# Neighbour lists from one search for the first eight ones of an adjacency row

**Trace summary.** How to read it: one execution, slowest core, us unless ns; L and a number is a source line. 1 busy time by engine, 2 the same in 40 slices (tenths; PEclk the granted TensorE clock), 3 DMA queues, 4 the chain that set the end, 5 groups by cost and what they waited for, 6 DMA issues and landing times. The chain is left out here.

```text
span 312.3 us, 3324 instructions; the slowest of 8 cores (303.8 to 312.3 us)
## 1 busy us (share of the span) xinstructions
PE 183.2 (59%) x935; PEld 85.1 (27%) x935; DVE 188.3 (60%) x307; ACT 84.9 (27%) x138; POOL 175.7 (56%) x185
## 2 busy tenths in 40 slices
PE   0058898696931000550648886639988759873272
PEld 0023444253520000220214332224433324341120
DVE  0578989999981631700717493368949278745204
ACT  0653258744531000200010130023514052434100
POOL 6198058869972877777747006606778909311032
PEclk9995979699985555596596999757999969977568
DMA  5799939996563899778988987950758500000001
GB/s 152 222 325 317 303 131 273 327 306 219 190 194 111 250 110 101 84 87 172 145 183 170 172 163 151 179 138 5 163 137 151 123 2 0 0 0 2 6 7 67
DMA packets 15420, 45.61 MB, mean 146 GB/s; under 512 B 2352, under 2 KB 2720, under 8 KB 14240
## 3 DMA queue, kind: packets, MB, share of 16 engines
q0 software_dynamic: 7680, 29.54, 45.3%
q1 hardware_dynamic: 7712, 15.76, 15.9%
HBM read 40.31 MB, written 4.98 MB: 145 GB/s over the span
## 5 line engine op out<-in xcount | busy, mean ns | idle before, releaser
L1160 PE MATMUL pacc<-room,idf 128*128 128x512 f32 x134 | 75.1, 698 | 50.6 <-DVE room L963 50.3
L782 POOL DMA_INDIRECT room<-table,edge_nodes x71 | 73.7, 1039 | 21.6 <-issue 21.3
L1160 PEld LDWEIGHTS pacc<-room,idf 128*128 128x128 f32 x134 | 28.0, 223 | 85.7 <-issue 84.8
L963 DVE TENSOR_TENSOR room<-room,el 128x512 f32<-128x512 f32 x65 | 42.6, 681 | 0.0
L928 DVE TENSOR_TENSOR es<-room,s 128x128 f32<-128x128 f32 (+1 forms) x9 | 3.5, 385 | 59.4 <-DMA room<-table,edge_nodes 59.4
L580 PE MATMUL psq<-wh,xh 128*128 128x512 f16 x64 | 27.7, 432 | 19.3 <-DVE xl L452 19.2
L800 POOL TENSOR_TENSOR ve<-mv,consts 128x1 f32<-128x1 f32 x8 | 3.3, 410 | 52.0 <-DVE mv L1018 52.0
L580 PE MATMUL psq<-wl,xh 128*128 128x512 f16 x64 | 27.7, 433 | 0.0
L580 PE MATMUL psq<-wh,xl 128*128 128x512 f16 x64 | 27.5, 430 | 0.0
L336 POOL TENSOR_TENSOR room<-room 128x2048 f32<-128x2048 f32 x4 | 20.0, 5002 | 2.9 <-DMA room<-adj,idx 2.0
L1186 PE MATMUL pm<-w_outh,h_t 128*128 128x512 f16 x64 | 21.5, 397 | 0.0
(11 more groups left out here) (183 smaller groups left out, 348.6 us busy)
## 6 DMA issues: line engine op xcount, KB each, us to landing
room<-x_t SPq DMA_DIRECT2D x3, 1024.0 KB, 13.2
table<-staged SPq DMA_DIRECT2D x8, 272.0 KB, 9.5
table<-picks SPq DMA_DIRECT2D x8, 272.0 KB, 6.0
room<-adj SPq DMA_DIRECT2D x2, 1024.0 KB, 15.1
room<-table,edge_nodes POOLq DMA_INDIRECT x71, 17.2
wf<-w_seq SPq DMA_DIRECT2D x1, 1024.0 KB, 7.8
xr<-x_t SPq DMA_DIRECT2D x1, 1024.0 KB, 21.3
wf<-w_gcn SPq DMA_DIRECT2D x1, 1024.0 KB, 7.5
```

Of the source, the lines that this page charges most:

```text
L782: nc.gpsimd.indirect_dma_start(nodes[:, n % BUFFERS, k, :], None, io["table"], bass.IndirectOffsetOnAxis(ap=lists.edges[:, ORDER[n], k:k + ...
L963: nc.vector.tensor_tensor(at, at, spread(el[:, n % 2, k, :][:, :, None], [P, H, DH]), ALU.mult).then_inc(weighed, 1)
L1160: last = nc.tensor.matmul(bank(n)[:], kept.idf[:], nodes[:, n % BUFFERS, k, 2 * H:TABLE], start=(k == 0), stop=(ORDER[n] == LONG and k == ...
```

**Timings so far.**

- time, median of 3 runs: 312.92 us (310.97 to 313.2)
- the profiled execution, slowest core (core 4): 312.3 us span
- spans of the 8 cores: 303.8 to 312.3 us
- busy: PE, DVE, ACT, POOL: 183.2, 188.3, 84.9, 175.7 us
- GpSimd multiplication by node numbers (L336), 4 tiles: 20.0 us
- VectorE multiplication by node numbers (L471), 4 tiles: 12.5 us
- VectorE eight largest (L479), 8 tiles: 18.0 us
- issue of table fetches (L782) on GpSimd, 71: 73.7 us

**Task.**

```python
seq = (x @ W_seq).reshape(N, H, DH)                     # N = 2048, H = 16, DH = 32
score1 = jnp.einsum('nhd,d->hn', seq, a1)
score2 = jnp.einsum('nhd,d->hn', seq, a2)
scores = leaky_relu(score1[:, :, None] + score2[:, None, :], 0.2)
scores = scores + (1.0 - adj)[None, :, :] * -65500.0
attn = softmax(scores, axis=-1)
hidden = jnp.einsum('hij,jhd->ihd', attn, seq).reshape(N, 512)
x1 = layernorm(x + elu(hidden @ W_out + b_out))
out = layernorm(x1 + (adj @ (x1 @ weight) + bias))
```

**Change tried.** The multiplications by node number go, on both engines. The search is one `max_index` on VectorE for eight ones in the row itself; eight ones are kept behind the 2048 elements of each row buffer, so that a missing neighbour gives an index of 2048 or more. Tests and list values follow from that (the list is now ascending, a missing neighbour still fetches node 0). The two code buffers are freed, so there are four row buffers in place of three. GpSimd now issues all row fetches, then all column fetches, with no arithmetic between them. In `find_long` the first two VectorE passes become one, which waits for the fetched row.

```diff
-CODED = [0, 1, 4, 7]
+ROW = N + K
-ROWS = 3
+ROWS = 4
+LONG_ROW = 2
...
             def fetch_edges(t):
                 if t >= ROWS:
                     pool.wait_ge(degreed, t - ROWS + 1)
-                    if t - ROWS in CODED:
-                        pool.wait_ge(coded_by_dve, CODED.index(t - ROWS) + 1)
-                    else:
-                        pool.wait_ge(coded, others.index(t - ROWS) + 1)
+                    pool.wait_ge(searched, t - ROWS + 1)
...
-            def encode(t):
-
-                pool.wait_ge(edges_in[t % ROWS], 16 * ((t - OT) // ROWS + 1))
-                pool.wait_ge(topped, t - 1)
-                pool.wait_ge(consts_ready, 6)
-                nc.gpsimd.tensor_tensor(code[t % 2], rows[t % ROWS], node1, ALU.mult).then_inc(coded, 1)
...
             pool.wait_ge(idx_ready, 2)
-            for t in range(OT, OT + ROWS):
+            for t in range(OT, RT):
                 fetch_edges(t)
             pool.wait_ge(wa_step, KC)
-            for t in range(OT, OT + ROWS):
-                fetch_columns(t)
-            for j, t in enumerate(others):
-                encode(t)
-                if OT + ROWS + j < RT:
-                    fetch_edges(OT + ROWS + j)
-            for t in range(OT + ROWS, RT):
+            for t in range(OT, RT):
                 fetch_columns(t)
...
-            def encode(t):
+            def search(t):
                 if t < OT:
                     dve.wait_ge(own_edges_in[t], 16)
                 else:
                     dve.wait_ge(edges_in[t % ROWS], 16 * ((t - OT) // ROWS + 1))
-                    dve.wait_ge(topped, t - 1)
-                nc.vector.tensor_tensor(code[t % 2], rows[t % ROWS], node1, ALU.mult).then_inc(coded_by_dve, 1)
-
-            def highest(t):
...
-                nc.vector.max(top[:, t, :], code[t % 2]).then_inc(topped, 1)
+                nc.vector.max_index(found[:, t, :], lists.eight_ones[:], lists.rows_ended[t % ROWS]).then_inc(searched, 1)
...
-            highest(0)
-            highest(1)
             w2_low(1)
             x_low(2)
-            highest(2)
-            encode(4)
-            highest(3)
-            highest(4)
+            search(2)
+            search(3)
             x_low(3)
-            highest(5)
+            search(4)
+            search(5)
             w2_low(0)
-            encode(7)
-            highest(6)
-            highest(7)
-
-            dve.wait_ge(topped, RT)
-            nc.vector.tensor_scalar(lists.is_edge[:, 0:RT], top[:], 0.0, None, ALU.is_gt)
-            nc.vector.tensor_scalar(lists.edges[:, 0:RT], top[:], -1.0, 0.0, ALU.add, ALU.max)
+            search(6)
+            search(7)
+
+            dve.wait_ge(searched, RT)
+            nc.vector.tensor_scalar(lists.is_edge[:, 0:RT], found[:], float(N), None, ALU.is_lt)
+            nc.vector.scalar_tensor_tensor(lists.edges[:, 0:RT], found[:], float(N), found[:], ALU.is_lt, ALU.mult)
...
             def find_long():
-                nc.vector.scalar_tensor_tensor(code[0], node1, lists.long_least[:], node1, ALU.is_lt,
-                                               ALU.mult).then_inc(numbered, 1)
-                dve.wait_ge(numbered, 1)
                 dve.wait_ge(lists.long_edges_in, 16)
-                nc.vector.tensor_tensor(code[1], lists.rows[LONG % ROWS], code[0], ALU.mult).then_inc(long_coded, 1)
-                dve.wait_ge(long_coded, 1)
-                nc.vector.max(top2[:], code[1]).then_inc(long_topped, 1)
+                nc.vector.scalar_tensor_tensor(lists.rest, lists.node, lists.long_last[:], lists.rows[LONG_ROW],
+                                               ALU.is_gt, ALU.mult).then_inc(long_masked, 1)
+                dve.wait_ge(long_masked, 1)
+                nc.vector.max_index(found2[:], lists.eight_ones[:], lists.rest_ended).then_inc(long_searched, 1)
```

More of the change, by code:

```diff
@@ L115, in __init__ @@
         self.idx_s1 = r.sb("idx_s1", [P, SETS], u32)
-        self.long_least = r.sb("long_least", [P, 1], fp32)
+        self.long_last = r.sb("long_last", [P, 1], fp32)
+        self.eight_ones = r.sb("eight_ones", [P, K], fp32)
         self.verdict = r.sb("verdict", [P, 3], fp32)
@@ L129, in __init__ @@
         features, held = KC * 2 * CB, BUFFERS * K * TABLE
-        room = r.sb("room", [P, max(held, features + (ROWS + 3) * N)], fp32)
+        room = r.sb("room", [P, max(held, features + (ROWS + 1) * ROW + N)], fp32)
         self.nodes = room[:, 0:held].rearrange("p (u k c) -> p u k c", u=BUFFERS, k=K)
@@ L133, in __init__ @@
         self.xs = [xs[:, 0], xs[:, 1], xs[:, 0], self.xr[:, OT:OT + KC]]
[L134 to L137, removed]
+        edges = room[:, features:features + (ROWS + 1) * ROW].rearrange("p (u n) -> p u n", n=ROW)
+        self.rows = [edges[:, u, 0:N] for u in range(ROWS)]
+        self.rows_ended = [edges[:, u] for u in range(ROWS)]
+        self.row_ends = edges[:, :, N:ROW]
+        self.rest = edges[:, ROWS, 0:N]
+        self.rest_ended = edges[:, ROWS]
+        self.node = room[:, features + (ROWS + 1) * ROW:features + (ROWS + 1) * ROW + N]
 def prepare(nc, kept, lists, io):
@@ L145, in prepare @@
         sc = kept.sc
-        xs, rows, code, node1, idx = lists.xs, lists.rows, lists.code, lists.node1, lists.idx
+        xs, rows, idx = lists.xs, lists.rows, lists.idx
         RC = (RT - OT) * P
@@ L178, in prepare @@
         degree = sb("degree", [P, RT], fp32)
-        top = sb("top", [P, RT, K], fp32)
+        found = sb("found", [P, RT, K], u32)
         is_long = sb("is_long", [P, RT], fp32)
@@ L230, in prepare @@
         degreed = sem("degreed")
-        coded_by_dve = sem("coded_by_dve")
-        coded = sem("coded")
-        topped = sem("topped")
+        searched = sem("searched")
         long_step = sem("long_step")
@@ L289, in _ @@
             nc.gpsimd.memset(listed[:, 0:OT], 1.0).then_inc(filled, 1)
+            nc.gpsimd.memset(lists.row_ends, 1.0).then_inc(filled, 1)
+            nc.gpsimd.memset(lists.eight_ones[:], 1.0).then_inc(filled, 1)
             for m in (flag16[:, OTHER:OTHER + 1], sofar[:, 0:1], long16[:, RT:RT + 1], long_sofar[:, 0:1]):
                 nc.gpsimd.memset(m, 0.0).then_inc(filled, 1)
-            pool.wait_ge(filled, 12)
+            pool.wait_ge(filled, 14)
             nc.gpsimd.affine_select(out=before[:], in_=before[:], compare_op=ALU.is_gt, fill=0.0, base=0,
@@ L302, in _ @@
                                         pattern=[[-1, P]], channel_multiplier=1).then_inc(consts_ready, 1)
-            nc.gpsimd.iota(node1, pattern=[[1, N]], base=1, channel_multiplier=0,
+            nc.gpsimd.iota(lists.node, pattern=[[1, N]], base=0, channel_multiplier=0,
                            allow_small_or_imprecise_dtypes=True).then_inc(consts_ready, 1)
@@ L315, in _ @@
                                             spread(av[:, a:a + 1, :], [P, H, DH]), ALU.mult).then_inc(multiplied, 1)
-            others = [t for t in range(RT) if t not in CODED]
             def fetch_edges(t):
@@ L485, in _ @@
             x_low(0)
-            dve.wait_ge(consts_ready, 6)
+            dve.wait_ge(filled, 14)
             for t in range(OT):
-                encode(t)
+                search(t)
             dve.wait_ge(seen_counted, 1)
@@ L492, in _ @@
             dve.wait_ge(flag_step, 1)
-            dve.wait_ge(filled, 12)
+            dve.wait_ge(filled, 14)
             nc.vector.tensor_copy(flag16[:, 0:OTHER], flag[:]).then_inc(flag_step, 1)
@@ L525, in _ @@
                                            ALU.subtract).then_inc(wa_split, 1)
-            highest(0)
-            highest(1)
             w2_low(1)
             x_low(2)
-            highest(2)
-            encode(4)
-            highest(3)
-            highest(4)
+            search(2)
+            search(3)
             x_low(3)
-            highest(5)
+            search(4)
+            search(5)
             w2_low(0)
-            encode(7)
-            highest(6)
-            highest(7)
-            dve.wait_ge(topped, RT)
-            nc.vector.tensor_scalar(lists.is_edge[:, 0:RT], top[:], 0.0, None, ALU.is_gt)
-            nc.vector.tensor_scalar(lists.edges[:, 0:RT], top[:], -1.0, 0.0, ALU.add, ALU.max)
-            nc.vector.tensor_copy(long_data[:, :, 1], top[:, :, K - 1]).then_inc(long_step, 1)
+            search(6)
[3 more added lines that the diff above has]
+            nc.vector.scalar_tensor_tensor(lists.edges[:, 0:RT], found[:], float(N), found[:], ALU.is_lt, ALU.mult)
+            nc.vector.tensor_scalar(long_data[:, :, 1], found[:, :, K - 1], -1.0, float(N), ALU.mult,
+                                    ALU.add).then_inc(long_step, 1)
             dve.wait_ge(degreed, RT)
@@ L565, in _ @@
             nc.vector.tensor_scalar(lists.idx_s1[:, LONG:LONG + 1], long_at[:, 0:1], float(TABLE // H), None, ALU.mult)
-            nc.vector.tensor_copy(lists.long_least[:], long_at[:, 1:2])
+            nc.vector.tensor_scalar(lists.long_last[:], long_at[:, 1:2], -1.0, float(N), ALU.mult, ALU.add)
```

(27 more changed lines are left out.)

**Estimate beforehand.** The prediction took the first stage, ending when the last table tile is written, to bound the gain: about 1 us (block 2), 3 us (block 3) and 3 us (last tile), about 7 us off, giving 306 us, between 302 and 310.5.

**Effect.** Run time went down by 3.2%.

The changed kernel took 301.71 us (median of 6 runs; 312.42 us before, beside them): 0.968 of the time before, 95% interval 0.963 to 0.974, so about 10 us less. The forecast was 306 us, 7 us less, between 302 and 310.5 us. Some executions of any kernel are over 1.5% above the fastest one, or have one die over 1% longer than the other at a lower granted clock (three of these six, the profiled one of 300.95 us among them), and the ratios and the times of the experiments leave those out; the changed kernel's median is then 302.0 us.

What follows compares the result with a forecast made beforehand.

Steps and rivals of the forecast that it cites:

- Price of the search for eight ones: On VectorE, the search was priced as MAX8, one pass over a row, 2.28 us; no profile row showed it.
- The way to the slow side: Search makes eight passes, about 18 us a tile, delaying the listing some 30 us: about 400 us; chance of slower 0.05.
- Block 2: First stage: gains little, about 1 us, because its projections also wait for ScalarE, which is held by row counts.
- the sum: About 7 us off the first stage; work saved on GpSimd and VectorE beyond that lies off the path.
- The wait ahead of block 3: First stage: last low halves of x ready near 62 us, so TensorE no longer waits before block 3: about 3 us.
- The last tile: End of first stage: columns arrive before they are needed, so the last table tile is staged about 3 us sooner again.
- VectorE's saved time: The change removes 12.5 us of VectorE work; what is saved beyond the sum lies off the path.
- The second stage: After the last table tile: should only shift, its first lists still waiting 11.78 us on DMA, issues and transfers unchanged.

**Why the prediction was right in direction and short in size.**

The prediction held that the first stage bounds the gain, that the second only shifts, and that about 7 us come off: 306 us, between 302 and 310.5. Measured: 301.7 us against 312.4, about 10 us less, at the lower edge of that range.

The main cause is GpSimd's queue in the first stage. Without its four multiplications it issued the last fetch of that stage at 75.7 us in place of 93.4 us (mean of the cores), adjacency rows and columns (`al`, of which ScalarE makes from_own) came before ScalarE asked for them, and the stage ended at 87.6 us in place of 98.6 us. Two runs show it from both sides. With only GpSimd's multiplications put back in their old places between the fetches the kernel took 307.6 us, and the second stage started 6.5 us later. With no arithmetic put back anywhere, but GpSimd's last six fetches held until the last tile was scored, the second stage started 3.6 us later, although the last tile was staged 2 us sooner; the time was 304.1 us, which alone is not clear of the noise.

Point by point:

- Price of the search for eight ones: one pass over a row, forecast at 2.28 us from the search for the eight largest. It took 2.295 us. The way to the slow side, eight passes for eight needles, did not happen.
- Block 2 was to gain about 1 us, since its projections also wait for ScalarE. Tile 8, its first, was staged 3.2 us sooner. This term was mis-sized. 1.2 us of it is older than the block: the listing of nodes, and the first row fetch with it, came sooner, a start that the sum left out. On core 4 the clock made more: TensorE had idled 2.65 and 1.37 us ahead of block 2, and its granted clock was 0.50 (the 1.2 GHz level) from 58 to 62 us; after the change it idled 0.68 us ahead of block 2 and was granted 1.00 (2.4 GHz) there, as the lines below this list show. That is not so on all cores: core 5 had a low stretch there in both kernels, core 0 only after the change. With two searches put ahead of the low half of x of block 2, so that it ended at 52.8 to 57.2 us, tile 8 slipped 1.1 us and the time did not move. So lateness up to 57 us is worth about what was forecast; the last 2 us of lateness of the kernel before (to 58.5 us) were not tried. How much of the rest the clock gave is argued from core 4 and not shown.
- The wait ahead of block 3 was to give 3 us. From tile 8 to tile 12 the gain grew from 3.2 to 7.3 us, so this term gave 4.1 us.
- The last tile was to be staged about 3 us sooner because columns no longer come late. From tile 12 to tile 15, the last, the gain grew by 2.3 us. That mean hides two cases: on cores 4 to 7 these three tiles took 8.7 us in place of 12.5, 3.8 us less, and on cores 0 to 3 11.5 in place of 12.2, because those cores lost 2 to 4 us between tiles 12 and 13 for a cause that stays open. But the step behind this term failed: the prediction, and the description of the kernel ahead of it, took the last tile for the end of the stage. In the kernel before, with from_own alone moved behind the last tile, that tile was staged 3.4 us sooner and the time stayed at 0.997 (0.993 to 1.001). GpSimd's fetches of x rows, issued up to 93.4 us, were still landing. The stage ends when the last of several tails is done. On six of the eight cores of the kernel before that was the tail of GpSimd's fetches, which the sum left out with the words that work saved beyond it lies off the path; on the other two the second stage started 0.26 us after the list of long rows (those with more than eight ones) was done, which hangs on VectorE's last search. That the fetches held the six is read from the traces, and from the run with the last six fetches held back in the changed kernel; no run frees them alone in the kernel before. The change freed all three tails together (the last search ended at 72.5 us in place of 88.3), which is why the sum still pointed the right way; in that it had luck.
- From the last tile to the second stage it took 8.0 us before and 6.6 us after: another 1.4 us that the sum did not have.
- VectorE's saved time was counted as mostly off the path. With 9 us of multiplications put back on it the second stage started 1.5 us later and the kernel took 301.35 and 302.06 us, no more than the changed kernel's 302.0, so this term held: it is worth up to about 1.5 us, part of it through row fetches that wait for searches.
- The parts do not add up to the whole by single restorations: 6.5 us (GpSimd) and 1.5 us (VectorE) of 10.9. The multiplications at the start, ahead of the listing, and both engines' work at once were not put back, and the fourth row buffer was not taken away by itself, so the last 3 us are argued and not shown. The listing that came 1.2 us sooner is a part of them.
- The second stage was to be the same and only to shift. Its first lists are waited for 24.6 us after its start, 24.8 us before. It lasted 193.6 us in place of 195.5 us; no run isolates that.

The clock of core 4 in stretches of 4 us (span of the stretch; busy time and count of PE, PEld, DVE, ACT and POOL; granted clock; share of the DMA engines; GB/s), the kernel before and then the changed one:

```profile
54.00:58.00 4.00, 0.75 (x24) 0.68 (x24) 4.00 (x1) 3.47 (x12) 3.23 (x2) 0.87 1.00 376
58.00:62.00 4.00, 3.65 (x9) 1.31 (x10) 3.90 (x3) 3.11 (x3) 3.98 (x2) 0.50 1.07 280
```

```profile
54.00:58.00 4.00, 3.32 (x58) 2.16 (x57) 3.77 (x3) 3.47 (x12) 0.94 (x1) 1.00 0.97 364
58.00:62.00 4.00, 4.00 (x31) 1.99 (x30) 3.02 (x3) 3.43 (x6) 3.15 (x2) 1.00 0.97 261
```

Before, TensorE was busy 0.75 us of the first four and was then granted half the clock; after, it was busy 3.32 us and kept the full clock.

How the two engines slow each other can be read from the timelines of core 4. VectorE's two-input subtraction took 6.60 us beside GpSimd's multiplication and 2.29 us without; its one-input search for the eight largest took 2.28 us beside it. The Trainium skill, in "SBUF — State Buffer", section "Who interferes with whom", says that a VectorE instruction with two SBUF inputs contends with a GpSimd one that reads SBUF, and that one with at most one, outside the two-port modes, does not; the trace agrees with both by these numbers.

**What to carry to other kernels.**

Look at a queue that issues transfers by what stands behind its arithmetic: four multiplications of 4.5 us on GpSimd cost this kernel about 6 us, since rows, columns and the last fetches all queued behind them, and changing their order only moved the wait (307.6 and 306.8 us). Where a stage ends for all engines together, list every tail with its time (last tile, last issued fetch, last landing) before pricing one of them: with the last tile alone sooner by 3.4 us nothing clear of the noise was gained here, with the fetches and the list of long rows sooner as well the stage ended 10.9 us sooner. After the change GpSimd stands idle for 9 us behind its last fetch (core 4); work put there, behind the fetches and not ahead of them, might be free, which no run tried.

**What the runs showed of the hardware.**

- Searching a row of 2056 float32 for the indices of eight equal needles took 2.295 us plus 0.09 us to load the needles, and it gave the positions of successive ones, eight in one pass.
- GpSimd's issue of an indirect fetch takes 0.94 us, and much longer beside VectorE's two-input arithmetic: 2.86 us in the run with GpSimd's multiplications put back, and once 4.89 us in the run with VectorE's, where a low half of weights and a multiplication ran back to back. The timeline of that run, core 4, GpSimd and then VectorE:

```profile
67.69 0.95 POOL L334 DMA_INDIRECT prod<-own_cols,idx_own  x1 [0.30 <-issue]
68.94 4.89 POOL L334 DMA_INDIRECT prod<-own_cols,idx_own  x1 [0.30 <-issue]
```

```profile
68.53 2.28 DVE L445 SCALAR_TENSOR_TENSOR w_outl<-own,w_outh 128x2048 f16<-128x2048 f32 x1
70.72 2.29 DVE L465 TENSOR_TENSOR room<-room 128x2048 f32<-128x2048 f32 x1
```

  The issue starts 0.4 us after VectorE's first instruction and ends 0.8 us after the end of the second.
- In the changed kernel the four cores of one die lost 2 to 4 us between tiles 12 and 13 (6.6 us apart on core 1, 2.9 us on core 4), in a stretch where their DMA engines were busy at shares of 0.74 to 1.33. On cores 0, 1 and 2 ScalarE had waits of 3.70, 4.40 and 2.67 us there for which the profile names no releaser on the core. What held them is open.
